# Scan stage: delta's projection as three row tiles at one position of the step

**Profile.** How to read it: one execution, slowest core, us unless ns; L and a number is a source line. 1 busy time by engine, 2 the same in 40 slices (tenths; PEclk the granted TensorE clock), 3 DMA queues, 4 the chain that set the end, 5 groups by cost and what they waited for, 6 DMA issues and landing times. The chain is left out here.

```text
span 3860.2 us, 47798 instructions
## 1 busy us (share of the span) xinstructions
PE 3348.4 (87%) x11093; PEld 1462.1 (38%) x11093; DVE 3111.4 (81%) x4521; ACT 2219.4 (57%) x3542; POOL 3046.7 (79%) x1670
## 2 busy tenths in 40 slices
PE   6999999899899998999899999999974699977776
PEld 1333333333333333333333333333331363446665
DVE  3999999999999999999999999999994302229996
ACT  4556666655655565666655665556641207866676
POOL 3999999999999998999999999999991000038995
PEclk8999999999999999999999999999997898989998
DMA  4666777766766676777766767667776662330001
GB/s 140 206 215 212 217 216 218 226 209 220 224 212 218 206 221 199 217 217 217 223 216 215 220 213 218 207 215 216 214 224 146 164 146 81 86 99 4 2 26 42
DMA packets 245460, 693.61 MB, mean 180 GB/s; under 512 B 119830, under 2 KB 120920, under 8 KB 193656
## 3 DMA queue, kind: packets, MB, share of 16 engines
q1 hardware_dynamic: 245208, 691.11, 59.7%
HBM read 648.73 MB, written 42.29 MB: 179 GB/s over the span
## 5 line engine op out<-in xcount | busy, mean ns | idle before, releaser
L905 POOL TENSOR_TENSOR m_c_sb<-m_hs,m_c_sb 128x1024 f32<-128x1024 f32 x768 | 1795.3, 2355 | 113.1 <-DVE m_hs L808 73.6
L492 PE MATMUL m_y_ps<-m_c_sb,m_ident 128*128 128x512 f32 x3072 | 1564.7, 616 | 0.0
L808 DVE TENSOR_TENSOR_SCAN m_hs<-m_da,m_carry,m_b_ps 128x512 f32<-128x512 f32 x896 | 1112.4, 1264 | 0.0
L492 PEld LDWEIGHTS m_y_ps<-m_c_sb,m_ident 128*128 128x128 f32 x3072 | 587.8, 197 | 700.9 <-issue 625.6
L808 DVE TENSOR_TENSOR_SCAN m_hs<-m_b_ps,m_carry,m_inflow 128x512 f32<-128x512 f32 x640 | 808.5, 1263 | 0.0
L874 POOL TENSOR_TENSOR m_inflow<-m_du,m_inflow 128x1024 f32<-128x1024 f32 x320 | 754.5, 2358 | 25.6 <-DMA m_inflow<-bc_rows 22.9
L677 ACT ACTIVATE m_b_ps<-m_delta,m_scan_w 128x512 f32<-128x512 f32 x640 | 437.2, 686 | 565.0 <-DVE m_hs L808 564.9
L793 DVE TENSOR_TENSOR m_b_ps<-m_du,m_b_ps 128x512 f32<-128x512 f32 x896 | 608.7, 679 | 145.9 <-PE m_b_ps L506 141.3
L677 ACT ACTIVATE m_da<-m_delta,m_scan_w 128x512 f32<-128x512 f32 x896 | 619.1, 708 | 1.4 <-DVE m_delta L740 0.2
L1877 POOL TENSOR_SCALAR t_hn<-t_tok,t_mv,t_r 128x96 f32<-128x96 f32 x256 | 181.8, 722 | 544.9 <-ACT t_r L1709 544.9
L506 PE MATMUL m_b_ps<-m_b_parts,m_sel 96*128 96x512 bf16 x896 | 351.6, 394 | 190.4 <-DVE m_hs L808 183.2
(11 more groups left out here) (179 smaller groups left out, 4003.4 us busy)
## 6 DMA issues: line engine op xcount, KB each, us to landing
m_c_sb<-bc_rows SPq DMA_DIRECT2D x256, 1024.0 KB, 4.7
m_c_sb<-bc_rows SPq DMA_DIRECT2D x256, 512.0 KB, 6.3
m_inflow<-bc_rows SPq DMA_DIRECT2D x192, 512.0 KB, 5.7
m_inflow<-bc_rows SPq DMA_DIRECT2D x256, 256.0 KB, 7.2
seq<-m_xr SPq DMA_DIRECT2D x32, 384.0 KB, 8.5
c_band<-band_dram SPq DMA_DIRECT2D x96, 112.0 KB, 3.2
m_xa<-in_x SPq DMA_DIRECT2D x16, 384.0 KB, 6.4
m_xr<-in_x SPq DMA_DIRECT2D x16, 384.0 KB, 5.7
```

The costliest lines, as they stand in the source:

```text
L492: last = mm(y_ps[:], ident[:], c_sb[:, QUAD * (q % C_RING) + slot, :], start=False, stop=(s == QUADS_T - 1 and slot == QUAD - 1))
L808: nc.vector.tensor_tensor_scan(hs[:, u % RING, :], factor, inflow_of, carry[:, u:u + 1], ALU.mult, ALU.add).then_inc(h_ready, 1)
L905: nc.gpsimd.tensor_tensor(c_sb[:, slot + i:slot + i + 2, :], hs[:, u % RING:u % RING + 2, :], c_sb[:, slot + i:slot + i + 2, :], ALU.mult) ...
```

**Old kernel.**

- median of 3 runs: 3862.71 us (3859.74 to 3871.88)
- the profiled execution, its span: 3861.94 us, 3860.2 us
- TensorE busy: 3348.4 us (87%)
- VectorE busy: 3111.4 us (81%)
- ScalarE busy: 2219.4 us (57%)
- GpSimd busy: 3046.7 us (79%)
- 1500 to 2000 us: PE, DVE, ACT, POOL busy: 458.68, 459.69, 297.19, 468.35 of 500 us
- granted TensorE clock from 1500 to 2000 us: 0.96 of full

**Computes.**

```python
xs, z = jnp.split(h @ in_w, 2, axis=-1)          # 192 channels each
xc = silu(causal_conv4(xs) + conv_b)
dbl = xc @ xproj_w
dt = dbl[..., :6]                                # the small factor: rank 6
Bm, Cm = dbl[..., 6:22], dbl[..., 22:]           # 16 states each
delta = jax.nn.softplus(dt @ dt_w + dt_b)        # 6 -> 192 channels
dA = jnp.exp(delta[..., None] * A)
dBx = delta[..., None] * Bm[:, :, None, :] * xc[..., None]
hstates = scan(dA, dBx)                          # h = dA * h + dBx along the 4096 pixels
y = jnp.einsum('blds,bls->bld', hstates, Cm) + Dp * xc
return (y * silu(z)) @ out_w
```

**Patch.**

`dts` grows to 96 rows. ScalarE writes the 12 rows of the small factor three times, at partitions 0, 32 and 64, each time out of PSUM; the packed weight holds each tile's 13 rows at the same partitions. Matmul `t` reads the 13 rows at partition `32 t`, so that the three stand on different rows of the TensorE array. All three are issued at unit 35. The signal that the factor is copied is given by the last copy.

```diff
+ROW = 32
...
-        factor = slice(img * RANK, (img + 1) * RANK)
-        a["dt_w"][:, factor, img] = w["dt_w"][:, :, 0:P]
-        a["dt_w"][:, factor, 2, lo:hi] = w["dt_w"][:, :, P:INNER]
-        a["dt_w"][:, 2 * RANK, img] = w["dt_b"][:, 0:P]
-        a["dt_w"][:, 2 * RANK, 2, lo:hi] = w["dt_b"][:, P:INNER]
+        for tile, cols, chans in ((img, slice(0, P), slice(0, P)), (2, slice(lo, hi), slice(P, INNER))):
+            at = tile * ROW
+            a["dt_w"][:, at + img * RANK:at + (img + 1) * RANK, tile, cols] = w["dt_w"][:, :, chans]
+            a["dt_w"][:, at + 2 * RANK, tile, cols] = w["dt_b"][:, chans]
...
-        dt_w = front_part("dt_w")[0:2 * RANK + 1, :].rearrange("r (t m) -> r t m", m=P)
+        dt_w = front_part("dt_w").rearrange("r (t m) -> r t m", m=P)
...
-        dts = sb("m_dts", [2 * RANK + 1, N])
+        dts = sb("m_dts", [TILES * ROW, N])
...
-                mm(front[:, t, :], dt_w[:, t, :], dts[:], start=True, stop=True).then_inc(delta_pre, 1)
+                rows = slice(t * ROW, t * ROW + 2 * RANK + 1)
+                mm(front[:, t, :], dt_w[rows, t, :], dts[rows, :], start=True, stop=True).then_inc(delta_pre, 1)
...
-                    if u == (34, 35, 35)[t]: project_delta(a, t)
+                    if u == 35: project_delta(a, t)
...
-                fn(dts[0:2 * RANK, :], front[2 * STATE_ROWS:X_OUT, 0, :], ACT.Copy).then_inc(dt_copied, 1)
+                for t in range(TILES):
+                    last = fn(dts[t * ROW:t * ROW + 2 * RANK, :], front[2 * STATE_ROWS:X_OUT, 0, :], ACT.Copy)
+                last.then_inc(dt_copied, 1)
```

**Effect.** Run time stayed within half a per cent, down by 0.25%.

| | before | after |
|---|---|---|
| median of 22 runs each | 3867.52 us (3853.69 to 3881.64) | 3857.88 us (3853.11 to 3864.64) |
| the profiled execution, its span | 3861.94 us, 3860.2 us | 3857.87 us, 3856.1 us |
| ratio after to before | | 0.9975, 95% interval 0.9964 to 0.9987 |

The kernel is faster by 9.6 us, 0.25%, which lies within the forecast range. The two columns differ less in their fastest runs (3853.69 and 3853.11 us) than in their slowest: 11 of the 22 runs before took more than 3868 us, none of the 22 after did. The 11 shorter runs before have a median of 3859.74 us, only 1.9 us above that of the kernel after. So the profile before, of a run of 3862 us, shows only a part of the difference.

A forecast was written before the change was run, and what follows sets the result against it. VectorE was taken to set the pace where delta is made, so TensorE's 61 us saved would end in idle time and ScalarE's 35 us of copies be absorbed. The sum was near zero: 3862 us, between 3846 and 3886.

The forecast's parts named there:

- no change as the likeliest case: Whole kernel: 3862 us, chance 0.6 for the same, 0.17 for faster, 0.23 for slower.
- The account of the steady steps: Where delta is made, VectorE sets the pace without idle time for some 27 us; TensorE then idles 5.35 us.
- the three matmuls would overlap and save 1.9 us a step: TensorE's matmuls of delta: 3.1 us a step become about 1.2, some 61 us saved in 32 steps.
- the saving would only lengthen TensorE's idle time: TensorE's gap before VectorE's scan frees a slot: 5.35 us grows to 7.2, and nothing is brought forward.
- the two added copies on ScalarE would be absorbed: Copies of 0.5 to 0.6 us each, 35 us in all, taken up by ScalarE's waits of about 1 us for VectorE.
- GpSimd's wait for its residual: Store of B's middle part and residual come 0.9 us later; waits of 0.8 us leave a loss of about 0.1.
- VectorE's own rate sets the step: From unit 31 to the next step's start VectorE runs at its own rate; earlier delta is taken up only at unit 42.
- the strongest way to the other side: TensorE slow for one more pair of matmuls after a longer gap: 0.9 us a step, 28 us, 3890 us; slower, chance 0.23.
- The step that fell short: Clock reasoning at TensorE's idle gap: two records behind it take 1.91 us against 1.12, and VectorE then waits 0.90 us.
- The sum: TensorE's saving lost in idle time, ScalarE's copies absorbed, GpSimd losing about 0.1 us: near zero, so 3862 us.

**Why the prediction came out right, and what it did not see.**

The forecast was 3862 us with no change as the likeliest case, because the saving would end in idle time; measured were 3857.88 us, a gain of 0.25% (ratio 0.9975, interval 0.9964 to 0.9987). The account of the steady steps held. Most of the gain has another source: **in some runs of the kernel before, TensorE's clock fell right behind the three 13-row matmuls that make delta in several of the first steps, which cost 12 to 13 us; with the change these long runs are gone.** In two runs of the kernel before of 3875 and 3876 us the clock stood at its lower level behind these matmuls in each of steps 1 to 4, which took about 92 us instead of 88.7. In runs of 3862 and 3865 us it did so once, in the first step, and by step 5 this had cost nothing that shows; in the trace of the changed kernel it never did. 11 of 22 runs before took more than 3868 us, and none of the 22 after. With the matmuls taken over 128 rows, weights of zero beside the 13, TensorE needed 2.90 us a step for them in place of 3.10 and the kernel took 3859.7 us against 3868.3 us, ratio 0.9979 (0.9967 to 0.9991): the whole gain within the intervals, from filled rows.

The falls behind delta do not explain all. The two profiled runs, of 3862 and 3858 us, part by 5.4 us ahead of the first step's delta already, where the kernel before still had TensorE's lower clock from 82 to 92 us (granted 0.50 against 0.85). This was so in all four of its traces; whether the change brings it about was not tried.

Point by point:

- That the three matmuls would overlap and save 1.9 us a step: right, 3.10 us became 1.13.
- That the saving would only lengthen TensorE's idle time: right, though not as one gap of 7.2 us; the gap of 5.35 us stayed, and one of 1.75 us came ahead of it. TensorE's waits for VectorE's scan rose from 161.7 to 213.7 us, and ten steps in the middle of the stage took 887.4 us before and 887.3 after.
- That the two added copies on ScalarE would be absorbed: right in the sum. Alone, in the kernel before, they gave a ratio of 0.9988 (0.9969 to 1.0008). A size was off: GpSimd's wait for its residual was foreseen to cost 0.1 us net a step; it grew by about 1 us a step (9.5 to 41.0 us in all), and was paid back by 26.2 us less of waiting for DMA and delta.
- That VectorE's own rate sets the step: only half of it. With 20 useless matmuls in TensorE's idle gap at the end of each step, the changed kernel took 3837.98 us, ratio to before 0.9904 (0.9876 to 0.9931), and its steps 88.11 in place of 88.74 us. The falls of the clock behind idle time hold the step too. This is also where the small gain of the step shown went: between its waits for TensorE on either side of delta VectorE took 26.8 instead of 26.9 us, and then waited 1.24 instead of 0.90 us for TensorE at the start of the next.
- The clock was named as the strongest way to the other side: a longer gap might cost 0.9 us a step more. The clock was the right place to look, with the wrong sign: that wait grew by 0.34 us, and the steady steps became no longer. The step that fell short is the one that looked for falls behind idle time only; the falls that mattered came while TensorE was busy, and none was in the steady step that was read.
- The sum took one profiled run for the kernel. The kernel before ran from 3853.7 to 3881.6 us, so its median, 3867.52 us, lay 5.6 us above its profile. That the changed kernel came within 4 us of the forecast 3862 is in part luck: no change, as forecast, would have been 3867.5 us.

What is not settled: the three 13-row matmuls in one piece at one position, with nothing else changed, gave 0.9986 (0.9973 to 0.9999) and no run above 3868 us either, where more falls were expected. Position thus has a share in the gain of the change, and which part of that gain is left for the row tiles is open; what decides on a fall was not tried.

**What to carry to other kernels.**

A matmul over few rows can cost more than its own time, here some 3 us in each of four steps: look at the granted clock and at the length of the full-size matmuls right behind it, in the first steps as well as in the steady ones, and try filling its rows with zeros (2.90 us for 128 rows, 3.10 for 13), putting such matmuls in one place, or packing several as row tiles. Time saved on an engine that then waits comes back as idle time; here filling an idle gap with useless matmuls, which kept TensorE's clock up for longer, was worth some 20 us, twice the change. Runs that spread over 28 us can hide more than one course of a kernel, and one profile shows only one of them.

**What the runs showed of the hardware.**

TensorE's clock fell from its upper level (2.4 GHz, granted 1.00) to its lower one (1.2 GHz, granted 0.50) while TensorE was busy without a gap: in one run of the kernel before it was busy for 4.00 of the 4 us up to 222 us, and granted 0.51 and 0.50 in the 6 us behind. In the 4.6 us before the fall it ran 13-row matmuls for 3.6 us; in the trace with 128 rows in the same places the clock stayed at 1.00 there. The Trainium skill ("TensorE: Matmul & The Clock Gate", Part 1) says that the clock is set by how busy TensorE has been, and has it fall after idle time; for the fall behind the idle gap of 5.35 us the trace agrees (the next two records took 1.91 us, against 1.02 us at the full clock), but the falls behind delta came without idle time, and there the measurement decides: being busy all along did not keep the clock up.

The same kernel also took two courses from run to run, in the four runs that were traced: one fall behind delta and 3862 to 3865 us, or four and 3875 to 3876 us, with the same program.
